# The fourth image of a vision-tower kernel: from split halves to plain f32 in parts

### What does this kernel compute?

```python
p = x.reshape(n, C, NP, PS, NP, PS)
p = p.transpose(0, 2, 4, 1, 3, 5).reshape(n, NP * NP, D_IN)      # 196 rows x 768
tokens = jnp.einsum('npd,hd->nph', p, W) + b                     # W: 192 x 768
tokens = jnp.concatenate([cls, tokens], axis=1)                  # 197 rows
h = tokens + pos_embed[None]
h = h + attention(layernorm(h))      # 12 heads, second-order polynomial in place of softmax
h = h + block(layernorm(h))          # softmax attention and an MLP, half the images in three widths
```

### Which lines change?

Image 3 becomes a streamed image: it lands in two parts, still in `hid_rest`, and both its token tiles are multiplied in plain f32 in the step of the first tile. Its cut is gone. The load of `in_b` waits for the image's product in place of its cut and stands later in the order. Image 6, which lands in `img[0]`, no longer waits for image 3's product but for image 0's. In `MERGE` the transposes of pair 0 now stand behind the step that multiplies image 3. The removed `FILL` dictionaries were empty.

```diff
-IMG_PARTS = [6, 2, 2]
-STREAMED = 3
+IMG_PARTS = [6, 2, 2, 2]
+STREAMED = 4
...
+def slot_before(b):
+
+    return 0 if b == 6 else b - IMG_SLOTS
...
     if step == (0, "l", "in_b", 0):
-        found.append((1, "a", "cut", 1))
+        found.append((1, "a", "tok", 3))
...
     if what == "img" and 2 * p + n > IMG_SLOTS:
-        q, m = divmod(2 * p + n - IMG_SLOTS, 2)
+        q, m = divmod(slot_before(2 * p + n), 2)
...
 MERGE = """
-Q2 S R A Q2 R S2 A3 Q A S A T A R S E R E2 Q A R A S3 A R T E2 Q T E A3 E A R I4 E A E2 I R2 T I Q A6 E3 A2 B A2 B A E B
+Q2 S R A Q2 R S2 A3 Q A S A2 R S E R E2 Q A R A2 R T E S3 E Q T E A3 E A R I4 E A E2 I R2 T I Q A6 E3 A2 B A2 B A E B R
...
             if task == "in_b":
-                sp.wait_ge(sem["cut_made"], plan.upto("cut_made", (1, "a", "cut", 1)))
+                sp.wait_ge(sem["tok_made"], plan.upto("tok_made", (1, "a", "tok", 3)))
...
-                        sp.dma_start(img[b][:, part, :], I["x"][b, :, part, :]).then_inc(part_in[b][k], 16)
+                        sp.dma_start(landing[b][:, part, :], I["x"][b, :, part, :]).then_inc(part_in[b][k], 16)
...
-                                ins = nc.tensor.matmul(psum[0:T, t, i * D:(i + 1) * D], img[b][:, c, i * T:(i + 1) * T],
+                                ins = nc.tensor.matmul(psum[0:T, t, i * D:(i + 1) * D], landing[b][:, c, i * T:(i + 1) * T],
                                                        w_tok[:, c, :], start=i == 0 and c == 0, stop=c == DC - 1,
...
                 v.wait_ge(sem["cut_high"], plan.upto("cut_high", step))
-                if b == 3:
-
-                    v.wait_ge(sem["tok_made"], plan.upto("tok_made", (0, "a", "tok", 1)))
                 nc.vector.tensor_tensor(img_low[b % IMG_SLOTS][:, :, :], landing[b],
```

More of the change, by code:

```diff
@@ L21 @@
 HC = HID // 128
-IMG_PARTS = [6, 2, 2]
-STREAMED = 3
+IMG_PARTS = [6, 2, 2, 2]
+STREAMED = 4
 WARM = 2
 GROUPS = 3
-FILL = {}
-FILL_HELD = {}
 BACKS = 4
@@ L188, in needs @@
         found.append((p, "a", "img", n))
-        if 2 * p + n == 3:
-            found.append((0, "a", "tok", 1))
         if 2 * p + n >= STREAMED + 2:
@@ L374 @@
 MERGE = """
-Q2 S R A Q2 R S2 A3 Q A S A T A R S E R E2 Q A R A S3 A R T E2 Q T E A3 E A R I4 E A E2 I R2 T I Q A6 E3 A2 B A2 B A E B
[L376 to L382, removed]
+Q2 S R A Q2 R S2 A3 Q A S A2 R S E R E2 Q A R A2 R T E S3 E Q T E A3 E A R I4 E A E2 I R2 T I Q A6 E3 A2 B A2 B A E B R
+A B A2 B I B3 E I E B I2 E A E3 A3 I E2 I A2 E F3 E3 A4 T F E3 I A F A F I2 F3 I2 E3 A2 M2 I3 E A4 E2 M3 I2 M I J2 I2 J
+M E2 S D I D J3 I M D A D M2 A2 E I D E A M I D M2 A2 E D E S J3 D A M A I2 A M2 D3 E2 C2 A2 I2 C M A2 D I E A I E2 M2 C
+M2 R C A2 N C E N A M A N I2 M H2 C3 I E H M H E H M E M2 I H N A E M H M I2 N2 H2 N E N2 E H E A2 E H E M I A I G3 H E2
+M I E2 M2 A2 E I2 M I A2 E A2 M G E3 A G A R G M G2 I G L2 A L A I M A3 L M2 I A2 L I E A4 L E I L I E2 I2 M L M K L2 I
+E2 K2 L2 M2 E I E I M I3 A M3 E A K E K2 A2 I3 A I A K2 A K E2 P2 A2 M P A I A2 P A3 M A3 M2 A E2 I A2 M2 I A2 M P M P2
+E3 I P2 E2 I E M I E2 P E P O P M E M O M2 E I M I E O3 E O M3 I E M I E I2 O E O2 E4 M3 E3 M E3 M2 E I2 E2 M2 E I3 E M
+I2 M E M I5 M I3 M2 I4 M5 I M13 I M
 """
@@ L849, in sync_step @@
                 if b > IMG_SLOTS:
-                    q, m = divmod(b - IMG_SLOTS, 2)
+                    q, m = divmod(slot_before(b), 2)
                     sp.wait_ge(sem["tok_made"], plan.upto("tok_made", (q, "a", "tok", 2 * m + 1)))
@@ L935, in tensor_step @@
             s = plan.slot.get(work_of(step))
[L936 to L940, removed]
             if step in plan.earlier_users:
                 wait_bank(pe, step)
[L943 to L947, removed]
             if what == "tok":
```

### What does the profiler show before the change?

One profiled execution on the slowest core, in us unless ns is written; L12 is line 12 of the kernel. 1 busy time (PEld: TensorE's weight loads), 2 busy tenths in 40 slices (PEclk: granted clock), 3 DMA queues, 4 the chain that ended last, 5 costly groups with the idle time before them and its releaser, 6 DMA issues.

```text
span 261.5 us, 7318 instructions; the slowest of 8 cores (259.3 to 261.5 us)
## 1 busy us (share of the span) xinstructions
PE 248.7 (95%) x2778; PEld 202.1 (77%) x2778; DVE 209.2 (80%) x516; ACT 192.5 (74%) x335; POOL 64.0 (24%) x54
## 2 busy tenths in 40 slices
PE   7888999999999999999999999999998999999994
PEld 5888997787898887868689687685676675778993
DVE  6358988668677898799999899987799991996744
ACT  1016479999776878997998899988889979927420
POOL 9012121201921347000760126701300004004000
PEclk9997999999999999999999999999999999999999
DMA  6998673720646737455000920007201000001002
GB/s 125 290 307 241 175 221 107 188 89 3 159 124 147 256 92 175 111 143 142 3 5 5 214 63 5 2 3 204 78 5 47 5 3 3 0 3 47 0 4 93
DMA packets 11920, 25.41 MB, mean 97 GB/s; under 512 B 3175, under 2 KB 6510, under 8 KB 11886
## 3 DMA queue, kind: packets, MB, share of 16 engines
q1 hardware_dynamic: 11022, 24.33, 33.5%
q10 hardware_dynamic: 864, 0.61, 1.3%
HBM read 9.02 MB, written 1.22 MB: 39 GB/s over the span
## 4 chain that ended last, share of the span: by engine, by line
PE 64%; DVE 17%; issue 6%; ACT 6%; DMA 4%; SPq 1%; POOL 0%; ACTq 0%; DVEq 0%
PE psum L739 36%; PE psum L957 7%; PE psum L968 4%; PE psum L1053 4%; PE psum L915 4%; DVE neg_max L1383 3%; DMA w_tok<-in_w_tok 2%; ACT probs L1172 2%; PE psum L989 2%; PE psum L766 2%; DMA k_st_b<-qk_lo 2%; PE psum L761 2%; DVE hid L1422 1%; DVE xT L1368 1%; PE psum L985 1%
## 5 line engine op out<-in xcount | busy, mean ns | idle before, releaser
L1172 ACT ACTIVATE probs<-psum 99x792 f32<-99x792 f32 x96 | 73.9, 832 | 9.4 <-PE psum L739 8.8
L1383 DVE TENSOR_REDUCE neg_max<-psum 99x4 f32<-99x788 f32 x48 | 45.2, 971 | 3.6 <-PE psum L739 3.3
L1225 POOL TENSOR_TENSOR rstd_b<-ve_b,neg_half 99x8 f32<-99x8 f32 (+1 forms) x8 | 11.9, 1484 | 113.7 <-DVE ve_b L1334 113.7
L1197 ACT ACTIVATE hid<-psum,bias_fc 128x396 f32<-128x396 f32 x48 | 26.3, 592 | 15.2 <-PE psum L739 13.5
L739 PE MATMUL psum<-probs,vt_b 99*32 99x198 f32 (+1 forms) x384 | 19.8, 335 | 0.0
L739 PE MATMUL psum<-probs,vt_a 99*32 99x198 f32 (+1 forms) x384 | 19.5, 335 | 0.2 <-ACT probs L1172 0.2
L957 PE MATMUL psum<-w_fc_l,img_high 128*99 128x192 f32 x120 | 17.7, 262 | 1.9 <-issue 1.9
L1376 DVE SCALAR_TENSOR_TENSOR qk_lo<-psum,q_scale,qk_hi 128x396 fp32r<-128x396 f32 x24 | 14.3, 626 | 4.8 <-ACT qk_hi L1151 4.7
L957 PEld LDWEIGHTS psum<-w_fc_l,img_high 128*99 128x99 f32 x120 | 16.1, 173 | 2.2 <-issue 2.2
L739 PE MATMUL psum<-k_st_b,q_st_b 63*99 63x198 f32 x192 | 17.1, 274 | 0.7 <-DMA k_st_b<-qk_lo 0.4
L739 PE MATMUL psum<-q_st_b,k_st_b 64*99 64x198 f32 x192 | 16.1, 275 | 0.5 <-DVE xn L1401 0.4
(11 more groups left out here) (148 smaller groups left out, 582.4 us busy)
## 6 DMA issues: line engine op xcount, KB each, us to landing
img<-in_x SPq DMA_DIRECT2D x12, 297.0 KB, 4.9
q_st_a<-qk_hi SPq DMA_DIRECT2D x16, 148.5 KB, 2.8
k_st_a<-qk_hi SPq DMA_DIRECT2D x16, 148.5 KB, 2.9
q_st_b<-qk_hi SPq DMA_DIRECT2D x16, 148.5 KB, 2.8
k_st_b<-qk_hi SPq DMA_DIRECT2D x16, 148.5 KB, 2.9
q_st_a<-qk_lo SPq DMA_DIRECT2D x8, 148.5 KB, 2.8
k_st_a<-qk_lo SPq DMA_DIRECT2D x8, 148.5 KB, 2.9
q_st_b<-qk_lo SPq DMA_DIRECT2D x8, 148.5 KB, 2.8
```

Of the source, the lines that this page charges most:

```text
L1172: nc.scalar.activation(probs[0:T, 2 * (w % GROUPS) + n % 2, :, :], psum[0:T, t:t + 2, 0:TP], func, bias=bias)\
L1197: ins = nc.scalar.activation(hid[:, k, :], psum[:, t, 0:TP], ACT.Gelu, bias=bias_fc1[:, n % 6:n % 6 + 1])
L1225: nc.gpsimd.tensor_tensor(rstd[k][:, first:2, :], ve[k][:, first:2, :], neg_half[:, 4 * first:8].rearrange("p (a b) -> p a b", b=4), ALU.p ...
L1383: nc.vector.tensor_reduce(dst, src, AX.X, ALU.max, negate=True).then_inc(sem[f"bank_read{t}"], 1)
```

### What were the times without the change?

| what | us |
|---|---|
| median of 3 runs | 263.16 (262.64 to 263.56) |
| the profiled execution, its own time | 263.33 |
| span of its slowest core (all: 259.3 to 261.5) | 261.5 |
| PE busy | 248.7 (95%) |
| DVE busy | 209.2 (80%) |
| ACT busy | 192.5 (74%) |
| chain that ended last: PE, DVE, ACT, DMA | 64%, 17%, 6%, 4% |

### What did the forecast say?

The prediction took TensorE as the bound where the change acts; projections some 1.0 us earlier, mostly reaching the end, gave 263.16 - 1.0 = 262.1 us, with a range of 260.6 to 263.9.

### What happened to the run time?

Change in run time: +0.54%.

The changed kernel took 264.11 us (median of 20 runs), the kernel before 263.03 us on the same chips; the ratio is 1.0054, 95% interval 1.0038 to 1.0069. It is slower: the medians are 1.1 us apart, and by the ratio, which is of means, it is about 1.4 us. The forecast was 262.1 us, with a range up to 263.9. The profiled execution took 264.02 us. In some executions the cores of one die show a lower clock and the time is some per cent longer; the ratios and the comparisons by core leave those executions and cores out.

What follows compares the result with a forecast made beforehand.

Steps and rivals of the forecast that it cites:

- The plain product of image 3 takes 4.03 us: On TensorE, 24 plain f32 instructions at 0.168 us each follow image 2 at once, so image 3 ends near 22.75 us.
- 2.2 to 2.6 us from the first transpose of the first pair to its projections: Pair 0, at full clock: 2.2 to 2.6 us from first transpose to xT, so projections start at 24.95 to 25.35 us.
- The new wait in it: On TensorE behind pair 0's transposes: about 1.2 us of the old 1.87 us hole returns, as their evacuation is uncovered.
- the rival that the forecast named: The new 1.2 us hole halves the clock under 2.90 us of projections: 265.1 us; slower by over 0.3% had chance 0.14.
- The projections start at 26.15 us before, so about 1.0 us is gained: Pair 0's projections on TensorE start at 24.95 to 25.35 us instead of 26.15, some 1.0 us earlier.
- The later weight load lies off the path: The weight load issued later, like the freed ScalarE work, should lie off the path; no size was given.
- The half clock, in all executions: Behind the old TensorE hole the clock falls: 0.50 while pair 0 is transposed, 0.62 under image 3's second tile.
- The kernel stays busy on TensorE, so most of it reaches the end: From the projections to the kernel's end, TensorE stays busy, so most of the 1.0 us gain should reach the end.

### Why was the prediction wrong?

The measured 264.1 us lies outside the range of 260.6 to 263.9, on the other side of the 263.2 it was counted from.

The main cause, as the runs show it: the change makes the load of the next weights wait for the product of the fourth image, and puts the transposes of the first pair behind that whole product. With the loads put back to their old time the changed kernel took 263.11 us and stands at 1.0017 of the kernel before, in place of 1.0054; with the product also made one token tile at a time, so that the transposes stand between the tiles, it took 262.64 us and stands at 0.9962. By the differences of these ratios the late loads cost about 0.37% and the order about 0.55%, and together they turn what was likely a small gain (0.9922 to 1.0001) into a loss. The split is rough, as each ratio has an interval of some 0.2 to 0.4% to either side and they come from different chips, and the two costs are not independent: undoing the order alone made things worse (1.0145).

- **The plain product of image 3 takes 4.03 us.** Right: 4.06 us. The Trainium skill, "FP8 and Floating Point Precision", section "TensorE Precision Notes", says that true FP32 takes four passes. Here a plain product is two instructions of 0.168 us each, 24 in 4.06 us. The traces agree roughly: the two instructions of a plain matmul take 0.336 us, 3.8 times the 0.089 us of one fp32r instruction. The whole image stands against 36 fp32r instructions in about 3.2 us for a split image (three in 0.27 us at the full clock).
- **2.2 to 2.6 us from the first transpose of the first pair to its projections.** Right: 2.34 us (3.74 to 6.08 us behind image 2). The new wait in it was put at 1.2 us and measured 1.50 on seven cores, 1.79 on one. It did not drop the clock: no core of the profiled run shows a half clock there, so the rival that the forecast named (265.1 us) did not happen in it.
- **The projections start at 26.15 us before, so about 1.0 us is gained.** This step failed first. 26.15 us was read on core 7, the slowest, where the wait for the cut was 1.87 us and the clock then stood at half for 3.41 us from 22.1 us. The other seven cores had no half clock there, and their waits for the cut were 0.73 to 2.09 us; the median of all eight is 1.19. Core 1 started its projections at 24.77 us. On the median core the distance from image 2 to the projections was 5.35 us, and the change makes it 6.08: a loss of 0.73 us where a gain of 1.0 was counted. Only on core 7 was there a gain (7.43 to 6.08 us), and it could not bring 1.0 us: core 0, with a full clock, took 260.9 us against the 261.5 of core 7. The cut's wait was real on every core, but the split product is shorter, and its second tile covered the evacuation of the transposes. The 1.50 us that stand there now are more than the wait that the change removed.
- **The later weight load lies off the path.** This step failed as well. That the weights themselves are wanted late is true. But SyncE issues in order: nine issues of 5 us and the load of the seventh image (image 6) stand in front of the copies of q and k that the scores read (the stacks). With the loads delayed and nothing else changed, the kernel before took 265.13 us, 1.0056 of itself. With the order undone and the loads late, SyncE went from one to the other almost without a pause, TensorE waited 2.3 to 3.8 us for the k stack, the clock fell to 0.50 on all eight cores, and the ratio was 1.0145. The Trainium skill, "DMA: Bandwidth & Descriptors", section "Queues, rings and completion order", says that on each DMA engine the descriptors of a queue are consumed in ring order. The traces agree, though they do not show the order inside a queue: in the changed kernel image 6's load was still in flight on seven of eight cores when the first low half of k was issued, and that took up to 4.72 us; in the kernel before it was so on one, for 0.1 us, and the same transfer took 2.79 to 3.01 us. With image 6 loaded ahead of the weights it took 2.8 us again.
- **The half clock, in all executions.** Such dips did not go away. In the 20 executions of the changed kernel 11 of 160 core spans had a mean clock under 0.9955 and averaged 263.0 us, against 260.7 for the rest, and in 10 of the 20 the slowest core was one of them. In the kernel before, timed beside the experiments, it was the slowest core in 4 of 16 executions on one chip and 2 of 12 on another; with the loads late in it, in 7 of 10; in the changed kernel with early loads, in none of 10. So part of what the late loads cost seems to come through the clock of the slowest core. That is not shown: the traced executions do not catch these dips in the changed kernel.
- **The kernel stays busy on TensorE, so most of it reaches the end.** Half right. From the seventh activation of the first pair's scores to the last activation of the MLP every kernel took 209.5 to 209.8 us, so what is lost by 45 us is lost for good. But TensorE at 95% busy did not set that stretch: the chain there runs over VectorE (the cuts, `qk_lo`), SyncE's queue and the k stack into ScalarE. Where both costs were undone, 1.06 us won at the projections became 0.5 at the first activation of the scores, and 0.8 at the end.

What stays open: why some stacks take 4.3 to 5.7 us and others 3.0. Image 6's load is one part. The traces hold 108 transfers of the first two low halves of k on the cores that can be compared. The 55 with no image load in flight at their issue and no 16 KB packet of the instruction queue (q8 on the page of the profile) beside them took 2.75 to 3.48 us. All 19 that took over 4.0 us had one or the other. The packets are a coincidence in time; no run moved them. They matter for the account: three of the five waits in the changed kernel, and one of 2.4 us with the loads early, were for a transfer of this second kind, so how much of them is due to the late loads is not shown.

### What carries over to other kernels?

Before counting a gain from a hole or a stretch of half clock, look at the same stretch on the other cores: what is cured on the slowest core alone brings the time no further down than the next core, here 0.6 us down. When a buffer's last reader moves, follow what its next tenant's load pushes in the same in-order queue; here the weights could wait, but not the stacks behind them. And when two tiles are fused into one step, ask which latency the second one used to cover.

### What did the runs show of the hardware?

A hole on TensorE did not decide by its length whether the clock fell. In the changed kernel holes of 1.50 us on seven cores and 1.79 on one left it full. In the kernel before, the hole of 1.87 us on core 7 was followed by 3.41 us at half clock, while one of 2.09 us on core 0 was not. With the loads late in the kernel before, a wait of 2.36 us for the k stack on core 7 left the clock full; in the changed kernel with its product made tile by tile and the loads late, waits of 2.3 to 3.8 us came with half clock on all eight cores, for 3.41 us on six and 6.83 us on two.

A load that leaves its queue later does not just come later itself. The weight block 1.9 us later and the image load behind it 2.7 us later cost 0.56%, about twice what was expected, mostly on the slowest core.
